# The first layer of a graph network as (A h) W in place of A (h W)

## The edit

The first layer is made as (adj h) W. The blocks of h, normalized and split, are stationary as they are; h is no longer transposed and the weight comes last. What moves is the transposed adj, now read as 16 squares of 512 x 512 (1 MB each, in pieces of 512 bytes). Squares 0 to 7 go by turns to chunks 0 and 1 of 512 rows, squares 8 to 15 to chunks 2 and 3; four squares complete a chunk of U = (adj h) transposed, 128 x 512 in four banks of PSUM. U is split by ScalarE and VectorE and multiplied with the weight (chunk_out). Layer norm is done in groups of four tiles beside the squares. The row sums of a square are taken in 16 pieces of 128 columns, and those of squares 0 to 3 are taken after a second load. The bias is added to x later, the order of the tiles in the second layer follows the chunks, and the kept transposed blocks are read in other pieces there; those parts are cut here, as are removed lines other than the few shown.

```diff
-    adj_src = adj.rearrange("(c t b) (q j) -> q t b c j", c=G, b=B, q=G)
+    adj_src = adj.rearrange("(c t h b) (q e j) -> q h e b c t j", c=G, t=Q, h=Q, q=G, e=Q)
...
+        def chunk_of(u):
+            return 2 * (u // 8) + u % 2
+        def quad_of(u):
+            return u % 8 // 2
+        AGAIN = 4
+        SUM_ORDER = (4, 5, 6, 7, 8, 9, 0, 1, 2, 3, 10, 11, 12, 13, 14, 15)
...
+            for u in range(UNITS):
+                par = u % 2
+                if u < AGAIN:
+                    sp.wait_ge(s_trn, u + 1)
+                    load_src(u + 2, par)
+                keep(u, par)
+                if u < 2:
+                    load_x(5 + u)
+                if u == 3:
+                    for d in range(ND):
+                        sp.dma_start(w_raw[:, d, :], weight[d * P:(d + 1) * P, :]).then_inc(s_w[d], 16)
+                if AGAIN <= u < 8:
+                    sp.wait_ge(s_rsum, summed(u))
+                    load_src(u + 2, par)
+                if u == 9:
+                    for v in range(AGAIN):
+                        sp.wait_ge(s_rsum, summed(8 + v if v < 2 else v - 2))
+                        load_src(v, v % 2)
+                    for v in range(2):
+                        sp.wait_ge(s_rsum, summed(2 + v))
+                        load_src(10 + v, v)
+                if 10 <= u < UNITS - 2:
+                    sp.wait_ge(s_rsum, summed(u))
+                    load_src(u + 2, par)
...
-            def transpose_h(t, par, reused=True):
...
-            def support(t, slot, reused=True, between=None):
...
+            def u_unit(u):
+                par, first, last = u % 2, quad_of(u) == 0, quad_of(u) == Q - 1
+                if u > 0:
+                    pe.wait_ge(s_bhi, u + 1)
+                    pe.wait_ge(s_blo, u + 1)
+                for k in range(Q):
+                    kt = Q * quad_of(u) + k
+                    if u == 0 and k == 0:
+                        first_block()
+                        continue
+                    if u < 8 and par == 0:
+                        pe.wait_ge(s_ahi, kt + 1)
+                        pe.wait_ge(s_alo, kt + 1)
+                    if u == 0 and k < Q - 1:
+                        pe.wait_ge(s_hi_head, k + 1)
+                        pe.wait_ge(s_lo_head, k + 1)
+                    if u == 0 and k == Q - 1:
+                        pe.wait_ge(s_bhi, 1)
+                        pe.wait_ge(s_blo, 1)
+                    h, a = u_operands(kt, k, par)
+                    for d in range(ND):
+                        if u >= 8 and first and k == 0:
+                            pe.wait_ge(s_x1, Q * par + d + 1)
+                        m = slice(d * P, (d + 1) * P)
+                        ins = product(acc[:, Q * par + d, :], (h[0][:, m], h[1][:, m]), a,
+                                      first and k == 0, last and k == Q - 1)
+                ins.then_inc(s_udone, 1)
...
+            def chunk_out(c):
+                for d in range(ND):
+                    pe.wait_ge(s_uhi, Q * c + d + 1)
+                    pe.wait_ge(s_ulo, Q * c + d + 1)
+                    if c == 0:
+                        pe.wait_ge(s_whi, d + 1)
+                        pe.wait_ge(s_wlo, d + 1)
+                    hi, lo = u_slot(c, d)
+                    for t in range(Q):
+                        if d == 0:
+                            pe.wait_ge(s_uhi, Q * c + t + 1)
+                            pe.wait_ge(s_ulo, Q * c + t + 1)
+                        if c == 3 and d == 0 and t == 0:
+                            pe.wait_ge(s_dvar, 1)
+                        m = slice(t * P, (t + 1) * P)
+                        ins = product(acc[:, Q * (c % 2) + t, :], (hi[:, m], lo[:, m]), (w_hi[:, d, :], w_lo[:, d, :]),
+                                      d == 0, d == ND - 1)
+                        if d == ND - 1:
+                            ins.then_inc(s_acc, 1)
+                    if d < ND - 1:
+                        ins.then_inc(s_uread, 1)
+                    if c == 2 and d == 1:
+                        pe.wait_ge(s_uhi, Q * 3 + 1)
+                        pe.wait_ge(s_ulo, Q * 3 + 1)
+                        row_totals()
...
+            for u in range(UNITS // 2):
+                u_unit(u)
+            chunk_out(0)
+            chunk_out(1)
+            for u in range(UNITS // 2, UNITS):
+                u_unit(u)
+            chunk_out(2)
+            chunk_out(3)
...
+            def split_cols(u, k, done):
+                n = slice(k * CW, (k + 1) * CW)
+                nc.scalar.activation(blk_hi[:, u % 2, n], tr[:, u % 2, n], ACT.Copy,
+                                     accum_out=col_part[:, chunk_of(u), Q * quad_of(u) + k:Q * quad_of(u) + k + 1])\
+                  .then_inc(done, 1)
...
+            def split_src(u):
+                act.wait_ge(s_trn, u + 1)
+                if u >= 2:
+                    act.wait_ge(s_udone, u - 1)
+                for k in range(Q - 1):
+                    split_cols(u, k, s_hi_part)
+                split_cols(u, Q - 1, s_bhi)
+            def sum_rows(u):
+                par = u % 2
+                if u < AGAIN:
+                    act.wait_ge(s_nat[par], 16 * G * (loads_of(8) + 1 + u // 2))
+                else:
+                    act.wait_ge(s_trn, u + 1)
+                for c in range(G):
+                    for t in range(Q):
+                        own = nat[:, par, (Q * c + t) * P:(Q * c + t + 1) * P]
+                        k = quad_of(u)
+                        ins = nc.scalar.activation(own, own, ACT.Copy,
+                                                   accum_out=row_part[:, k, Q * chunk_of(u) + t, c:c + 1])
+                ins.then_inc(s_rsum, 1)
+            def split_u(c, d):
+                act.wait_ge(s_udone, u_done(c))
+                if c % 2 == 1 and d >= 2:
+                    act.wait_ge(s_uread, 3 * (c - 1) + d - 1)
+                if c == 0 and d == 0:
+                    act.wait_ge(s_alo, NT)
+                if c == 2:
+                    act.wait_ge(s_acc, 2 * Q)
+                nc.scalar.copy(u_slot(c, d)[0], acc[:, Q * (c % 2) + d, :]).then_inc(s_uhi, 1)
...
+            root(1, 0, 1)
+            center(0)
+            split_h(0)
+            center(1)
+            root(2, 1, 2)
+            split_head(0)
+            split_head(1)
+            split_h(1)
+            split_head(2)
             center(2)
             center(3)
+            split_head(3)
+            root(3, 2, 4)
+            split_h(2)
+            split_h(3)
+            split_src(1)
+            def layer_norm(g):
+                for t in range(Q * g, Q * g + Q):
+                    center(t)
+                root(3 + g, Q * g, Q * g + Q)
+                for t in range(Q * g, Q * g + Q):
+                    split_h(t)
+            layer_norm(1)
+            split_src(2)
+            split_src(3)
+            layer_norm(2)
+            sum_rows(4)
+            split_src(4)
+            sum_rows(5)
+            split_src(5)
+            layer_norm(3)
+            sum_rows(6)
+            split_src(6)
+            sum_rows(7)
+            split_src(7)
+            sum_rows(8)
+            split_src(8)
+            sum_rows(9)
+            for d in range(ND):
+                split_u(0, d)
+            split_u(1, 0)
+            split_u(1, 1)
+            split_src(9)
+            split_u(1, 2)
+            split_u(1, 3)
+            for u in range(AGAIN):
+                sum_rows(u)
+            sum_rows(10)
+            sum_rows(11)
+            for u in range(10, UNITS):
+                split_src(u)
+                if u + 2 < UNITS:
+                    sum_rows(u + 2)
...
+            def transposed(u, k):
+                par = u % 2
+                blocks = nat[:, par, :].rearrange("p (c t k a) -> p c t k a", c=G, t=Q, k=Q)
+                return nc.vector.transpose(
+                    tr[:, par, k * CW:(k + 1) * CW].rearrange("p (t c b) -> p c t b", t=Q, c=G), blocks[:, :, :, k, :])
+            def transpose_src(u):
+                par = u % 2
+                dve.wait_ge(s_nat[par], 16 * G * loads_of(u))
+                if u >= 2:
+                    dve.wait_ge(s_keep[par], 16 * (u // 2))
+                    dve.wait_ge(s_blo, u - 1)
+                for k in range(Q):
+                    ins = transposed(u, k)
+                ins.then_inc(s_trn, 1)
+            def transpose_head(k):
+                dve.wait_ge(s_nat[0], 16 * G)
+                transposed(0, k).then_inc(s_trn_head if k < Q - 1 else s_trn, 1)
...
+            layer0_stats(0, n)
             variance(0)
+            layer0_stats(1, n + 2)
             variance(1)
+            inv_std(0, n + 4)
+            transpose_head(0)
+            transpose_head(1)
+            split_h(0)
+            split_head(0)
+            inv_std(1, n + 7)
+            transpose_head(2)
+            split_head(1)
+            split_h(1)
+            transpose_head(3)
+            layer0_stats(2, n + 10)
```

(223 more changed lines are left out.)

452 lines of the change are left out of this document (148 added, 304 removed).

## What the kernel has to compute

```python
# x: 2048 x 512, adj: 2048 x 2048, weight: 512 x 512, all float32
h = relu(layernorm(x))
x = x + adj @ (h @ weight) + bias
h = relu(layernorm(x))
s = (adj + adj.T) * 0.5 + eye;  deg = s.sum(axis=1);  dinv = deg ** -0.5   # 0 where deg <= 0
adj2 = dinv[:, None] * s * dinv[None, :]
x = x + (adj @ adj2) @ h
```

## Where the time went without the edit

| what | before |
|---|---|
| median of 3 runs | 578.28 us (578.15 to 579.21) |
| profiled execution | 578.03 us, span 576.2 us |
| TensorE matmul busy | 568.8 us, 99% |
| VectorE busy | 390.1 us, 68% |
| ScalarE busy | 285.4 us, 50% |
| GpSimd busy | 53.9 us, 9% |
| granted TensorE clock | 0.9 or more of full speed in all 40 slices, 1.00 over the span |
| DMA | 97.94 MB, 170 GB/s in the mean |

### Its profile

One profiled execution on the slowest core, in us unless ns is written; L12 is line 12 of the kernel. 1 busy time (PEld: TensorE's weight loads), 2 busy tenths in 40 slices (PEclk: granted clock), 3 DMA queues, 4 the chain that ended last, 5 costly groups with the idle time before them and its releaser, 6 DMA issues. The chain is left out here.

```text
span 576.2 us, 9553 instructions
## 1 busy us (share of the span) xinstructions
PE 568.8 (99%) x3092; PEld 494.7 (86%) x3092; DVE 390.1 (68%) x507; ACT 285.4 (50%) x861; POOL 53.9 (9%) x58
## 2 busy tenths in 40 slices
PE   8999999999999999999999999999999899999997
PEld 6887888888888888888888888888889899999997
DVE  6888647565565546975644435539599998779772
ACT  4577797677677673433232422135826333333330
POOL 0333411113113111000000000000000000000000
PEclk9999999999999999999999999999999999999999
DMA  7997989756757557799966766622225444442411
GB/s 231 243 204 150 245 248 292 201 163 217 198 164 219 145 180 185 191 231 242 221 200 175 208 188 196 192 73 73 74 91 165 125 150 130 147 146 79 144 38 36
DMA packets 79679, 97.94 MB, mean 170 GB/s; under 512 B 6176, under 2 KB 55328, under 8 KB 77344
## 3 DMA queue, kind: packets, MB, share of 16 engines
q1 hardware_dynamic: 77056, 92.95, 57.8%
q0 software_dynamic: 2304, 4.20, 4.3%
q10 hardware_dynamic: 288, 0.39, 0.2%
HBM read 76.55 MB, written 20.97 MB: 169 GB/s over the span
## 5 line engine op out<-in xcount | busy, mean ns | idle before, releaser
L407 PE MATMUL acc<-act_hi,blk_hi 128*128 128x512 f32 (+2 forms) x768 | 275.2, 358 | 0.5 <-DVE blk_lo L906 0.5
L409 PE MATMUL acc<-act_hi,blk_lo 128*128 128x512 f32 (+2 forms) x768 | 275.0, 358 | 0.0
L408 PE MATMUL acc<-act_lo,blk_hi 128*128 128x512 f32 (+2 forms) x768 | 275.0, 358 | 0.0
L906 DVE TENSOR_TENSOR blk_lo<-tr,blk_hi 128x1024 fp32r<-128x1024 f32 (+2 forms) x79 | 114.3, 1448 | 79.4 <-ACT blk_hi L726 60.3
L407 PEld LDWEIGHTS acc<-act_hi,blk_hi 128*128 128x128 f32 x768 | 145.1, 189 | 21.7 <-issue 0.7
L409 PEld LDWEIGHTS acc<-act_hi,blk_lo 128*128 128x128 f32 x768 | 145.1, 189 | 21.4
L408 PEld LDWEIGHTS acc<-act_lo,blk_hi 128*128 128x128 f32 x768 | 145.1, 189 | 21.2
L643 ACT ACTIVATE blk_hi<-tr 128x128 fp32r<-128x128 f32 x256 | 75.3, 296 | 39.2 <-issue 18.7
L726 ACT CAST blk_hi<-tr 128x1024 fp32r<-128x1024 f32 x32 | 33.7, 1052 | 111.6 <-PE acc L409 101.8
L817 ACT CAST blk_hi<-tr 128x1024 fp32r<-128x1024 f32 x29 | 30.3, 1051 | 46.3 <-PE acc L409 37.3
L643 ACT ACTIVATION_READ_ACCUMULATOR blk_hi<-tr 128x1 f32 x256 | 48.0, 187 | 0.0
(11 more groups left out here) (115 smaller groups left out, 584.1 us busy)
## 6 DMA issues: line engine op xcount, KB each, us to landing
tr<-adj_t_blocks SPq DMA_DIRECT2D x50, 512.0 KB, 4.5
nat<-in_adj_dram SPq DMA_DIRECT2D x64, 256.0 KB, 5.8
adj_t_blocks<-tr SPq DMA_DIRECT2D x16, 1024.0 KB, 3.9
nat<-in_adj_dram SPq DMA_DIRECT2D x128, 128.0 KB, 3.0
late<-adj_t_blocks SPq DMA_DIRECT2D x10, 512.0 KB, 5.1
res<-in_L_gnn_bias_dram POOLq DMA_DIRECT2D x16, 256.0 KB, 10.2
out_dram<-res SPq DMA_DIRECT2D x62, 64.0 KB, 3.0
res<-in_x_dram SPq DMA_DIRECT2D x8, 256.0 KB, 7.4
```

Of the source, the lines that this page charges most:

```text
L407: nc.tensor.matmul(dst, w[0], a[0], start=first, stop=False)
L408: nc.tensor.matmul(dst, w[0], a[1], start=False, stop=False)
L409: return nc.tensor.matmul(dst, w[1], a[0], start=False, stop=last)
L906: nc.vector.tensor_tensor(lo, raw, hi.bitcast(fp32), ALU.subtract).then_inc(s_blo, 1)
```

## Measured

New time over old: 1.0883, so slower.

The changed kernel takes 629.76 us (median of 4 runs, 628.87 to 630.04), the kernel before 578.34 us on the same chip (578.15 to 579.21). The ratio is 1.0883, with a 95% interval from 1.0865 to 1.0902.

What follows compares the result with a forecast made beforehand. The prediction took TensorE to bound the stage, with the line on ScalarE and VectorE making it wait: about 40 us of start and waits plus 7, less 15 there before, about +32 us, so 610 us, range 593 to 621.

Steps and rivals of the forecast that it cites:

- Taking the transposes of h off TensorE wins about 7 us: First layer, TensorE: transposes cost 0.45 us beyond the product, 7.2 us for 16 tiles; at best the new order saves about 6 us.
- The change adds work on ScalarE, 16 row sums of 128 elements for four of 512: Row sums on ScalarE: 16 activations at 0.29 us each, 4.7 us a square.
- Transposes, row sums, casts and low part stand in one line of 11.9 us a square: From square 4 on: 11.9 us a square against 10.9 us of products, so TensorE waits about 1 us a square.
- A wait of some 9 us before the first product with the weight: Before the first product with W: squares 8 and 9 precede the splits of U, only square 7 covers; some 9 us.
- The start and the waits up to the first product with the weight come to about 40 us: First layer up to the first product with W: low part of square 1 at 29 us, square 4 about 68; about 40 us.
- Square 10 and those behind it add some 7 us: First layer, from square 10 on: some 7 us more, added to the start and waits before.

## Looking back

### Why the prediction was right in direction and too low

The forecast was slower, 610 us with a range of 593 to 621; measured were 629.8 us. The direction held, and so did the line across the engines that it rested on. Two terms of the sum were too small, by 7 and by 13 us, and two things had no term at all: late loads of adj and products at half clock.

- *Taking the transposes of h off TensorE wins about 7 us, and products stay the same in number.* There are 960 in both kernels. The 7.2 us count 16 tiles, two of which are transposed ahead of the first product, so 6.3 us stood behind it. No run shows it as a gain: the second layer lasts 342.3 us in both kernels to within 0.1 us, and with row sums and loads both out of the way the first layer still ended 10.4 us later than before (second layer's first product at 244.3 us against 233.9). There the first product came at 16.1 us, three waits of 6.0 us in all followed it, and some 3.7 us more were mostly products at half clock. In the kernel before the start at 7.3 us and the transposes behind it come to 13.6 us.
- *The change adds work on ScalarE, 16 row sums of 128 elements for four of 512.* True of the row sums, not of the engine: in exchange the casts, 16 short activations before, became four long ones. ScalarE was busy 285.4 us in both kernels, VectorE 390.1 and 392.9.
- *Transposes, row sums, casts and low part stand in one line of 11.9 us a square, against 10.9 us of products.* Right: the low parts in the changed kernel are 12.0 us apart, and 15.2 us where layer norm stands between. With the row sums cut from 16 activations to one, the kernel took 610.2 us in place of 629.8, and with four activations 611.4.
- *A wait of some 9 us before the first product with the weight.* Measured 7.9 us.
- *The start and the waits up to the first product with the weight come to about 40 us.* Here a term was mis-sized. That product came at 134.3 us, with 384 x 0.2267 = 87.1 us of products ahead of it, so 47.2 us: 19.7 us up to the first product, 22.1 us of waits behind it, and the rest mostly half clock. The low part of square 1, put at 29 us, ended at 36.1 us, and that of square 4, put at about 68, at 74.5. The statistics of the second tile of x waited until 14.5 us, because its load stood behind the first square in the queue and the square came in pieces of 512 bytes. With that tile loaded first the kernel took 627.2 us, with pieces of 2 KB 621.7 us.
- *Square 10 and those behind it add some 7 us.* This is the step that failed most. From the first product with the weight to the second layer are 285.8 - 134.3 = 151.6 us, of which 576 x 0.2267 = 130.6 us are products and 0.9 us the row totals: 20.1 us. Two things were not in the sum. Second loads of squares 0 to 3 and the load of square 10 follow one another through two buffers; VectorE waited 19.4 us for square 10 while the banks for square 9 stood unemptied behind that wait, and TensorE waited 5.6 and 4.7 us before squares 9 and 10. And after waits the clock fell: 9, 10 and 9 products at 134, 174 and 192 us ran 0.43 us apart in place of 0.23, 1.7 to 2.1 us each time.

With the 15.4 us that the kernel before loses in its first layer, the sum comes out: 47.2 + 20.1 - 15.4 = 51.9 us, where the forecast had 40 + 7 - 15 = 32.

The main cause of the measured outcome is that the squares are not ready in time, for two reasons that hide one another. One is the order in which a square is made ready: VectorE's transposes, ScalarE's row sums and casts and VectorE's low part wait for each other, 12.0 us a square against 10.9 us of products, where the kernel before transposed the next strip while it cast the one in hand and summed rows behind the casts. The other is loads of adj that land late; that they come in pieces of 512 bytes in place of 2 KB, as a row's part in a square is one block of 128 elements, is part of it. With the row sums cut to one activation a square the kernel took 610.2 us (19.6 us won), with pieces of 2 KB alone 621.7 us (8.0 us won), with both 588.4 us: 41.3 of the 51.4 us. Both kernels leave out or replace part of the data, so they are measurements and not repairs. No run kept all the work and changed only the order of a square's steps, and none left out the second loads of squares 0 to 3; what either would win stays open. Against the kernel before as run beside it, 9.8 us were left; 4.7 of them went with an earlier load of the second tile of x and short statistics (583.7 us). The other 5.1 us were not taken apart further; the trace of that kernel has the first product at 13.2 us and waits of 1.1 and 2.3 us behind it.

On the loads there is a statement to set beside this. The Trainium skill, in "DMA: Bandwidth & Descriptors", section Specifications, gives 512 bytes or more as the smallest transfer for line rate. The trace doesn't bear that out for this pattern, and the measurement decides: from 4 to 14 us 180 GB/s were moved where adj came in pieces of 512 bytes and 247 GB/s with pieces of 2 KB. Part of that is DMA engines not kept at work, a share of 0.78 against 1.02; from 16 to 18 us, with shares of 1.09 and 1.08, it was 199 against 234 GB/s.

### What to carry to other kernels

When a matrix is cut in another shape, count again what each piece costs the engines beside TensorE, and the length of a contiguous run in a load. The count alone is not enough: here ScalarE's work was the same in both kernels. So write the work of one piece as a line across the engines, with the order of each program, see which of its steps waits for which, and compare the whole turn with the products' time; ScalarE was 45% busy here and VectorE 63%, and the turn was still too long. If removing one limit wins half of what it should, look in that run's trace for the next one, and run both together before calling either small.

### What was not expected of the hardware

The clock of TensorE fell after waits that were short. In the changed kernel, after 3.95, 7.9, 5.6 and 4.7 us the products ran 0.43 us apart at a granted clock of 0.50, which is the 1.2 GHz level, and then 0.227 us. After 3.4 us before square 2 they did not. Yet with row sums cut and pieces of 2 KB together, a wait of 1.86 us was followed by eight such products, and with the row sums cut alone, waits of 2.38 and 3.87 us were followed by eight each, though the first few products behind them still ran at the full clock. So the length of one wait alone doesn't decide it in these rows.

The Trainium skill, "TensorE: Matmul & The Clock Gate", Part 1: The HAM clock gate, says that the clock has these two levels and that the engine's recent activity chooses between them. The distances above, 0.43 and 0.227 us, agree with the two levels.

An activation with an accumulated sum costs ScalarE 0.29 us for 128 elements and 0.61 us for 512, start to start, so four short ones take 1.2 us where one long one takes 0.6.
